# A causal mask folded into the contraction, with four column-group triangles, and later places for the attention division

## The chip, the cores and the metric

The kernel runs on one core of a Trainium2 chip. The metric is the device time of one execution in microseconds (us). The engines are TensorE (PE in the profile; PEld is its loading of weights), VectorE (DVE), ScalarE (ACT), GpSimd (POOL) and SyncE (SP), which here issues every DMA.

## The reference

Input: x [4, 256, 512] float32, 32 query heads and 8 key/value heads of 16 numbers each.

```
x = x + layernorm(attn(layernorm(x)))      # rotary q and k, causal softmax(q k^T / 4) v, then @ wo
x = x + layernorm(ffn(layernorm(x)))       # base product + bias + top-2-of-8 low-rank experts
attn: scores = q k^T / 4; scores = scores + (-inf above the diagonal); softmax; @ v; @ wo
```

## The kernel before, in words

**Attention by groups.** Work is split into 8 groups `gi` (batch `gi // 2`, half of the heads `gi % 2`), each of 4 units (one key/value head with its 4 query heads), so 32 units. q and k are held as three bfloat16 parts each, and a score is one product over 6 x 16 = 96 rows of contraction (`SROWS`). Two more rows (`TROWS` = 98) carry the negated row maximum as two bfloat16 parts against ones in k. The parts go out to DRAM scratch (`q_scr`, `k_scr`) and come back in the wanted layout into a ring of five slots (`qst`, `kst`), by `load_q` (line 344, 96 rows of 16 heads x 256 tokens, 512 bytes each) and `load_k` (line 351).

**One loop of steps, n = 0 to 44, written out for each engine.** At step n TensorE makes the scores of unit n for the maximum: `scores` (bank 0, first 128 queries against first 128 keys: one mask product, line 1045, then 4 products of 128 columns, line 1049), then `scores_t` of unit u = n - 9 (transposed scores with the maximum rows, 3 products of 512 columns, line 1091), then `scores_more` (banks 1 and 2: one mask product, line 1060, then 8 products of 128 columns, line 1065). A mask product is identity (128 x 128) times a tile of four copies of the 128 x 128 triangle, 512 columns. VectorE reduces bank 0 (line 921) and banks 1 and 2 (line 924), which frees them for step n + 1. ScalarE takes the exponentials of unit u (lines 692 and 695), GpSimd zeroes what lies above the diagonal (line 516, `affine_select`), and `attend` (line 1106) multiplies by v in four column groups of 32, in three pieces a group of 4 units: at steps n = 14 + 4 gi, and the two after it.

**After each group of 4 units** VectorE splits the maxima in two parts (lines 934, 935, at n = 4 gi + 4), TensorE turns them (`turn_max`, line 1074), ScalarE copies them (line 702), and SP puts them in the rows of q (`stack_max`, line 358). Numerators and denominators are copied from PSUM (line 276), sent by 8 DMAs (`send_out`, lines 371 and 373), the denominators inverted on VectorE (line 828), stored (line 379) and spread (line 387, `rden_bc`). Then, for batch b: `divide(b)` on GpSimd (line 488, numerators times `rden_bc`), the high copy `attn_h` (ScalarE line 633 for b = 0; VectorE line 942 for b = 1), and `attn_low_part(b)` on GpSimd (line 493). `project_out(t)` (line 1129) is the output projection of 128 tokens; for t = 2 b and 2 b + 1 it waits for `attn_low` of batch b.

**Places.** Each engine runs its own list in order, so a wait holds all that stands behind it in that list. GpSimd in the loop: the `affine_select` of u = n - 9, then at given n a residual (`residuals`, lines 503 and 508), a `divide`, an `attn_low_part`. `EARLY` = {40: 0, 43: 1} puts the steps of the first two token tiles (normalisations, residuals) in the loop; `EARLY_OUT` = {33: 0, 40: 1} puts `project_out(0)` and `(1)` there on TensorE. From tile 2 on they run after the loop (`tile_step`).

**SP** at the start: loads, `write_q(0)`, `load_q(0)`, `load_q(2)`, `write_k` (12 DMAs, line 329), `load_k(0)`, `load_k(1)`, `write_q(2)` (line 313), `load_q(1)` and so on.

Of the kernel before, what the change touches and what calls it, by code (L numbers as in the profile page):

```python
# [19 lines left out]
BF16 = mybir.dt.bfloat16  # L20
# [5 lines left out]
P = 128  # L26
# [20 lines left out]
SROWS = TERMS * HEAD_DIM  # L47
TROWS = SROWS + MAX_PARTS
RING = 5
PRING = 8  # L50
ST_LAG = 9
MAX_LAG = 6
PV_LAG = 14
STEPS = 4 * (GROUPS - 1) + PV_LAG + 3

MAX_STEP = {4 * gi + MAX_LAG - (gi == GROUPS - 1): gi for gi in range(GROUPS)}
# [6 lines left out]

EARLY_OUT = {UNITS + 1: 0, UNITS + ST_LAG - 1: 1}

# [12 lines left out]

def build(nc, x, wq, wk, wv, wo, wcat, lora_b, bias, tables, ident, maskq, iota, out):
    ctx = ExitStack()  # L80
    with ctx:
# [10 lines left out]
        def sem(name):  # L92
            return ctx.enter_context(nc.semaphore(name))
# [21 lines left out]
        ident_bf = sb("ident_bf", [P, P], BF16)  # L115
        mask_f = sb("mask_f", [P, P])
        mask_bf = sb("mask_bf", [P, REP, P], BF16)
        iota_sb = sb("iota_sb", [P, EXPERTS])
# [51 lines left out]

        q_scr = nc.dram_tensor("q_scr", [2, SROWS, GROUP_HEADS, TOKENS], BF16, kind="Internal").ap()
        k_scr = nc.dram_tensor("k_scr", [2, SROWS, KV_HEADS, HALF], BF16, kind="Internal").ap()
# [4 lines left out]
        ident_loaded = sem("ident_loaded")  # L177
        mask_loaded = sem("mask_loaded")
        wq_loaded = [sem(f"wq_loaded{g}") for g in range(2)]
        tab_loaded = sem("tab_loaded")  # L180
# [102 lines left out]
        def _(sp):  # L283
# [10 lines left out]
            sp.dma_start(wq_sb[:, :, 256:512], wq_v[:, :, 256:512]).then_inc(wq_loaded[1], 16)  # L294
            sp.dma_start(mask_f[:, :], maskq).then_inc(mask_loaded, 16)
            sp.dma_start(wo_sb[:, :, :], wo.rearrange("(r p) n -> p r n", p=P)).then_inc(late_loaded, 16)
            sp.dma_start(wcat_sb[:, :, :], wcat.rearrange("(c p) n -> p c n", p=P)).then_inc(late_loaded, 16)
# [4 lines left out]
            def write_q(i):  # L302

                half, g = SETS[i]
                dst = q_scr[g].rearrange("(s i f) h n -> i (f h) s n", s=TERMS, i=2)
# [33 lines left out]
            def load_q(gi):  # L339

                b, g = divmod(gi, 2)
                sp.wait_ge(scr_written[set_of[b // 2, g]], WRITES_Q)
                wait_ring(gi)
                sp.dma_start(qst[0:SROWS, gi % RING, :, :], q_scr[g, :, :, b * SEQ:(b + 1) * SEQ])\
                    .then_inc(qk_loaded[gi % RING], 16)
# [43 lines left out]

            write_q(0)  # L390
            load_q(0)
            load_q(2)
            for part in range(PARTS):
# [35 lines left out]
        def _(pool):  # L429
# [80 lines left out]
            for n in range(STEPS):  # L510
# [14 lines left out]
                if n in EARLY:  # L525
                    residuals(EARLY[n])
                b, r = divmod(n - PV_LAG - 12, 8)
                if r == 0 and 0 <= b < BATCH - 2:
                    divide(b)
                if r == 5 and 0 <= b < BATCH - 2:  # L530
                    attn_low_part(b)
                if n in SPLIT_WEIGHTS:
# [15 lines left out]
        def _(act):  # L548
# [127 lines left out]
            for n in range(STEPS):  # L676
# [30 lines left out]
                if n in SPLIT_WEIGHTS:  # L707
# [9 lines left out]
                    nc.scalar.copy(high, whole).then_inc(weight_high, 1)  # L717
                if n == PV_LAG + 15:
                    attn_high_part(0)
# [18 lines left out]
        def _(dve):  # L738
# [31 lines left out]
            for t in range(TILES):  # L770
# [8 lines left out]
            nc.vector.tensor_copy(ident_bf[:, :], ident_sb[:, :]).then_inc(bf_const, 1)  # L779
            nc.vector.tensor_copy(mask_bf[:, :, :], mask_f[:, :].unsqueeze(1).broadcast_to([P, REP, P]))\  # L780
                .then_inc(bf_const, 1)
# [133 lines left out]
            for n in range(STEPS):  # L915
# [43 lines left out]
        def _(pe):  # L959
# [67 lines left out]
            def scores(n):  # L1027

                gi, k = divmod(n, GROUP_KV)
                slot = gi % RING  # L1030
                if k == 0:
                    pe.wait_ge(qk_loaded[slot], 32 * (gi // RING + 1))
                if n == 0:

                    pe.wait_ge(bf_const, 2)
                    pe.wait_ge(v_ready, 2)
                    pe.wait_ge(rope_mul, 4)
                    pe.wait_ge(pool_const, 4)
                else:
                    pe.wait_ge(s0_free, n)  # L1040
                gj, r = divmod(n - MAX_LAG - 1, 4)
                if r == 0 and 0 <= gj < GROUPS:

                    pe.wait_ge(mrow_ready, gj + 1)
                nc.tensor.matmul(ps[:, 0, :], ident_bf[:, :], mask_bf[:, :, :].rearrange("p r k -> p (r k)"),  # L1045
                                 start=True, stop=False, skip_group_check=True)
                for r in range(REP):
                    h = k * REP + r
                    last = nc.tensor.matmul(ps[:, 0, r * P:(r + 1) * P], qst[0:SROWS, slot, h, 0:P],  # L1049
                                            kst[0:SROWS, slot, k, 0:P], start=False, stop=(r == REP - 1),  # L1050
                                            skip_group_check=True)
                last.then_inc(s0_psum, 1)

            def scores_more(n):

                gi, k = divmod(n, GROUP_KV)
                slot = gi % RING
                if n >= 1:
                    pe.wait_ge(s12_free, n)
                nc.tensor.matmul(ps[:, 2, :], ident_bf[:, :], mask_bf[:, :, :].rearrange("p r k -> p (r k)"),  # L1060
                                 start=True, stop=False, skip_group_check=True)
                for r in range(REP):
                    h = k * REP + r
                    for kt in range(2):
                        last = nc.tensor.matmul(ps[:, 1 + kt, r * P:(r + 1) * P], qst[0:SROWS, slot, h, P:2 * P],  # L1065
                                                kst[0:SROWS, slot, k, kt * P:(kt + 1) * P], start=(kt == 0),
                                                stop=(r == REP - 1), skip_group_check=True)
                last.then_inc(s12_psum, 1)

# [186 lines left out]
```

## Time and profile before

| | us |
|---|---|
| median of 3 runs (246.9 to 251.7) | 250.37 |
| time of the profiled execution | 249.82 |
| its span, first to last instruction | 248.1 |
| busy: PE / DVE / ACT / POOL | 205.2 / 170.8 / 135.9 / 118.6 |
| first scores (n = 0) start | 53.43 |
| last scores (n = 31) start | 136.92 |
| `project_out(2)`, the first work after the loop, starts | 173.79 |

Shares of busy time are means over stages with different limits; what a change is worth is read from the stage where it lies. The starts of `scores` in order of n, to follow the steps: 53.43, 55.46, 58.60, 61.33, 65.27 (n = 4), 67.31, 68.79, 71.63, 73.11, 75.02, 77.42, 80.26, 82.02, 84.17, 87.41, 90.38, 93.25 (n = 16), 96.11, 97.87, 101.20, 105.27 (n = 20), 108.13, 110.14, 113.28, 116.13, 118.98, 121.30, 124.27, 127.13, 129.99, 133.95, 136.92 (n = 31).

### The profile page before, as it was taken

To read this page: it belongs to the slowest core of one execution; us is meant where nothing else is said; L and a number is where in the kernel's file an instruction comes from. 1 tells how busy PE (TensorE), PEld (TensorE's weight loads), DVE (VectorE), ACT (ScalarE), POOL (GpSimd) and SP (SyncE) were. 2 spreads that over 40 slices of the span, in tenths; PEclk is the share of its full clock that TensorE was granted. 3 is DMA by queue.
4 is the path that set the end of the run, shared out by engine and by line. 5 is a ranking of instruction groups with operands and counts; after the bars stand their busy time and mean duration, and the time that the engine had idled before them with its cause. 6 is when DMAs were issued, how large, how long until landed. Compare 5 with 4: busy or idle time off the path is not lost.

```text
span 248.1 us, 3794 instructions
## 1 busy us (share of the span) xinstructions
PE 205.2 (83%) x1304; PEld 122.8 (49%) x1304; DVE 170.8 (69%) x358; ACT 135.9 (55%) x238; POOL 118.6 (48%) x93
## 2 busy tenths in 40 slices
PE   0599999997768899899996878199898989998760
PEld 0484834443444444344443241014677769887650
DVE  1882517688698877686869813215898998888875
ACT  2241513303136967778767638235376496788681
POOL 8100414544095957969418631865264354322132
PEclk9999999999999999999999999659999999999995
DMA  6996078986997008874840403210341001101113
GB/s 188 363 376 239 3 254 162 291 267 183 205 303 151 5 28 266 168 163 89 171 91 4 90 7 87 48 44 9 89 89 43 3 0 42 42 4 42 42 44 127
DMA packets 34066, 29.88 MB, mean 120 GB/s; under 512 B 3968, under 2 KB 29568, under 8 KB 34048
## 3 DMA queue, kind: packets, MB, share of 16 engines
q1 hardware_dynamic: 34048, 29.65, 44.8%
q8 instruction: 10, 0.16, 0.3%
q14 instruction: 8, 0.07, 0.1%
HBM read 17.19 MB, written 10.09 MB: 110 GB/s over the span
## 4 chain that ended last, share of the span: by engine, by line
PE 29%; DVE 21%; DMA 14%; SPq 11%; ACT 11%; issue 9%; POOL 4%; POOLq 0%; ACTq 0%; DVEq 0%
DMA region_b<-q_scr 5%; ACT L553 4%; DVE stats L749 4%; PE ps L1091 4%; PE ps L1106 3%; PE ps L1006 3%; PE ps L1154 3%; DMA q_scr<-region_c 3%; PE ps L982 3%; PE ps L996 3%; DVE nmax L924 3%; SPq L329 2%; SPq L313 2%; PE ps L1065 2%; DMA x_sb<-x 2%
## 5 line engine op out<-in xcount | busy, mean ns | idle before, releaser
L924 DVE TENSOR_REDUCE nmax<-ps 128x4 f32<-128x1024 f32 x32 | 39.1, 1223 | 10.1 <-PE ps L1065 10.0
L516 POOL TENSOR_SCALAR_AFFINE_SELECT region_a<-region_a 128x1024 f32<-128x1024 f32 x32 | 35.3, 1109 | 21.5 <-ACT region_a L695 21.2
L692 ACT ACTIVATE region_a<-ps 128x512 f32<-128x512 f32 x32 | 19.2, 600 | 27.4 <-PE ps L1091 26.8
L695 ACT ACTIVATE region_a<-ps 128x1024 f32<-128x1024 f32 x32 | 32.7, 1022 | 0.5 <-PE ps L1091 0.5
L1106 PE MATMUL ps<-region_a,v_aug 128*32 128x512 f32 x192 | 27.0, 641 | 5.2 <-POOL region_a L516 5.2
L1091 PE MATMUL ps<-region_b,kst 98*128 98x512 bf16 x96 | 27.7, 393 | 3.6 <-DMA region_b<-mrow 2.7
L996 PE MATMUL ps<-region_a,region_c 128*128 128x512 f32 x64 | 29.0, 598 | 0.0
L921 DVE TENSOR_REDUCE nmax<-ps 128x4 f32<-128x512 f32 x32 | 21.8, 682 | 7.5 <-PE ps L1049 7.2
L553 ACT ACT_TABLE_LOAD x17 | 21.8, 1283 | 1.1 <-PEq L1250 0.8
L559 ACT ACTIVATE std<-mv,eps_sb 128x1 f32<-128x1 f32 x32 | 9.4, 294 | 23.4 <-DVE mv L750 23.2
L444 POOL TENSOR_TENSOR region_a<-region_a 128x512 f32<-128x512 f32 x4 | 6.5, 1630 | 28.2 <-DVE region_a L797 28.2
L503 POOL TENSOR_TENSOR region_b<-x_sb,region_b 128x512 f32<-128x512 f32 x7 | 9.0, 1286 | 22.9 <-ACT region_b L622 22.9
L1065 PEld LDWEIGHTS ps<-kst,region_b 96*128 96x128 bf16 x256 | 17.0, 97 | 5.5
L1065 PE MATMUL ps<-kst,region_b 96*128 96x128 bf16 x256 | 19.6, 219 | 0.0
L508 POOL TENSOR_TENSOR x_sb<-x_sb,region_b 128x512 f32<-128x512 f32 x8 | 10.2, 1279 | 18.1 <-ACT region_b L622 18.1
L1045 PE MATMUL ps<-mask_bf,ident_bf 128*128 128x512 bf16 x32 | 12.4, 386 | 7.8 <-DVE nmax L921 3.5
L996 PEld LDWEIGHTS ps<-region_a,region_c 128*128 128x128 f32 x64 | 11.6, 190 | 12.8 <-issue 12.8
L797 DVE TENSOR_TENSOR region_a<-ps,region_c 128x512 f32<-128x512 f32 x16 | 9.9, 684 | 10.3 <-PE ps L982 5.5
L276 DVE COPY o_sb<-ps 128x512 f32<-128x512 f32 x6 | 4.1, 691 | 17.8 <-PE ps L1106 17.8
L1154 PE MATMUL ps<-wcat_h,xn_h 128*128 128x324 f32 x64 | 11.5, 322 | 5.6 <-ACT xn_h L639 5.5
L1091 PEld LDWEIGHTS ps<-region_b,kst 98*128 98x128 bf16 x96 | 7.6, 99 | 17.0 <-ACT region_a L695 4.3
L749 DVE BATCH_NORM_STATS2 stats<-x_sb 128x6 f32<-128x512 f32 x16 | 11.0, 688 | 7.1 <-DMA x_sb<-x 6.1
(102 smaller groups left out, 426.4 us busy)
## 6 DMA issues: line engine op xcount, KB each, us to landing
region_b<-q_scr SPq DMA_DIRECT2D x8, 768.0 KB, 6.6
q_scr<-region_c SPq DMA_DIRECT2D x8, 384.0 KB, 3.4
x_sb<-x SPq DMA_DIRECT2D x8, 256.0 KB, 5.7
q_scr<-region_c SPq DMA_DIRECT2D x8, 256.0 KB, 3.4
attn_t<-o_sb SPq DMA_DIRECT2D x32, 64.0 KB, 2.3
rden_bc<-r_scr SPq DMA_DIRECT2D x8, 256.0 KB, 3.4
out<-region_b SPq DMA_DIRECT2D x8, 256.0 KB, 2.0
kst<-k_scr SPq DMA_DIRECT2D x8, 192.0 KB, 2.9
```

The lines of the kernel that those rows point to most:

```text
L516: pool.affine_select(out=blocks, in_=blocks, compare_op=ALU.is_ge, fill=0.0, base=0, pattern=[[0, 2], [0, REP], [1, P]], channel_multiplie ...
L553: nc.scalar.activation(unused[:, k, t:t + 1], eps_sb[:, 0:1], (ACT.Exp, ACT.Sqrt)[k])
L692: nc.scalar.activation(probs[:, u % PRING, 0, :], ps[:, 3, :], ACT.Exp, scale=float(HEAD_DIM) ** -0.5).then_inc(exp_done, 1)
L695: nc.scalar.activation(probs[:, u % PRING, 1:3, :], ps[:, 4:6, :], ACT.Exp, scale=float(HEAD_DIM) ** -0.5).then_inc(exp_done, 1)
L749: link(nc.vector.bn_stats(stats[:, k, t, :], src))
L921: nc.vector.tensor_reduce(nmax[:, gi % 2, 0, heads], ps[:, 0, :].rearrange("p (r k) -> p r k", r=REP), AX.X, ALU.max, negate=True).then_in ...
L924: nc.vector.tensor_reduce(nmax[:, gi % 2, 1, heads], ps[:, 1:3, :].rearrange("p a (r k) -> p r a k", r=REP), AX.XY, ALU.max, negate=True). ...
L996: last = nc.tensor.matmul(ps[:, SET_BANKS[i][ri], :], wq_sb[:, c, col:col + P], xn_t[:, c, half * HALF:(half + 1) * HALF], start=(c == 0), ...
L1065: last = nc.tensor.matmul(ps[:, 1 + kt, r * P:(r + 1) * P], qst[0:SROWS, slot, h, P:2 * P], kst[0:SROWS, slot, k, kt * P:(kt + 1) * P], st ...
L1091: last = nc.tensor.matmul(ps[:, 3 + j, :], kst[0:TROWS, slot, k, kt * P:(kt + 1) * P], qst[0:TROWS, slot, k * REP:(k + 1) * REP, qt * P:(q ...
L1106: last = nc.tensor.matmul(ps[32 * j:32 * j + 32, 6 + qt, :], v_aug[:, 2 * b + kt, g * GROUP_KV + j, :], probs[:, u % PRING, qt + kt, :], s ...
L1154: last = nc.tensor.matmul(ps[:, 4 + 2 * (t % 2) + hf, 0:CATH], act_part[:, t % 2, c, :], w[:, c, hf * CATH:(hf + 1) * CATH], start=(term = ...
```

## The change

1. **Mask.** The 512-column mask products go. Three rows (98 to 100) are added to the contraction of the two diagonal blocks: in q a row marks the 32 queries of block j, in k it holds a large negative number for all keys of later blocks. What stays inside the four diagonal blocks of 32 is added after the scores by four products of 32 columns of the identity with a [4 x 32] tile of triangles (128 moving columns each), each in its own column group (`mask_blocks`). The off-diagonal block keeps 96 rows.
2. **What this needs.** Two DMAs of marks (3 rows each, all ring slots) between `load_q(0)` and `load_q(2)` on SP; `load_q` brings 98 rows rather than 96, two of them zeros, which one DMA in the initial loads writes to the scratch; the mask tiles get smaller.
3. **Places.** `divide(0)` 26 to 28 and `divide(1)` 34 to 37; `attn_low_part(0)` 31 to 32 and `(1)` 39 to 41; high copies 29 to 30 and 38 to 40; `project_out(0)` 33 to 34.

```diff
+BLOCKS = 4
+BLOCK = P // BLOCKS
+MROWS = TROWS + BLOCKS - 1
+DIVIDE = {28: 0, 37: 1}
+ATTN_HIGH_0, ATTN_HIGH_1, ATTN_LOW = 30, 40, {32: 0, 41: 1}
-EARLY_OUT = {UNITS + 1: 0, UNITS + ST_LAG - 1: 1}
+EARLY_OUT = {UNITS + 2: 0, UNITS + ST_LAG - 1: 1}
...
+            sp.dma_start(q_scr[:, SROWS:TROWS, :, :].rearrange("g z h n -> g z (h n)"),
+                         zero.bitcast(BF16).rearrange("(g z) n -> g z n", g=2)).then_inc(zero_written, 16)
...
-                sp.dma_start(qst[0:SROWS, gi % RING, :, :], q_scr[g, :, :, b * SEQ:(b + 1) * SEQ])\
+                if gi == 0:
+                    sp.wait_ge(zero_written, 16)
+                sp.dma_start(qst[0:TROWS, gi % RING, :, :], q_scr[g, :, :, b * SEQ:(b + 1) * SEQ])\
...
             load_q(0)
+            sp.wait_ge(pool_const, 3)
+            sp.wait_ge(xnt_psum, TILES)
+            sp.dma_start(kst[TROWS:MROWS, :, :, :], kmark.bitcast(BF16).rearrange("j (k n) -> j k n", k=GROUP_KV)
+                         .unsqueeze(1).broadcast_to([BLOCKS - 1, RING, GROUP_KV, SEQ])).then_inc(marks_loaded, 16)
+            sp.dma_start(qst[TROWS:MROWS, :, :, :], qmark.bitcast(BF16).rearrange("j (h n) -> j h n", h=GROUP_HEADS)
+                         .unsqueeze(1).broadcast_to([BLOCKS - 1, RING, GROUP_HEADS, SEQ])).then_inc(marks_loaded, 16)
             load_q(2)
...
-                b, r = divmod(n - PV_LAG - 12, 8)
-                if r == 0 and 0 <= b < BATCH - 2:
-                    divide(b)
-                if r == 5 and 0 <= b < BATCH - 2:
-                    attn_low_part(b)
+                if n in DIVIDE:
+                    divide(DIVIDE[n])
+                if n in ATTN_LOW:
+                    attn_low_part(ATTN_LOW[n])
...
-                if n == PV_LAG + 15:
+                if n == ATTN_HIGH_0:
                     attn_high_part(0)
...
-                if n == PV_LAG + 24:
+                if n == ATTN_HIGH_1:
...
+                    pe.wait_ge(marks_loaded, 32)
...
-                nc.tensor.matmul(ps[:, 0, :], ident_bf[:, :], mask_bf[:, :, :].rearrange("p r k -> p (r k)"),
-                                 start=True, stop=False, skip_group_check=True)
                 for r in range(REP):
                     h = k * REP + r
+                    nc.tensor.matmul(ps[:, 0, r * P:(r + 1) * P], qst[0:MROWS, slot, h, 0:P],
+                                     kst[0:MROWS, slot, k, 0:P], start=True, stop=False, skip_group_check=True)
+                mask_blocks(0).then_inc(s0_psum, 1)
+
+            def mask_blocks(bank):
+
+                for j in range(BLOCKS):
+                    own = slice(j * BLOCK, (j + 1) * BLOCK)
+                    last = nc.tensor.matmul(ps[own, bank, :].rearrange("p (r k) -> p r k", r=REP)[:, :, own],
+                                            ident_bf[:, own], mask_bf[:, :, :], start=False, stop=(j == BLOCKS - 1),
+                                            skip_group_check=True)
+                return last
...
+                    for kt, rows in enumerate((SROWS, MROWS)):
+                        nc.tensor.matmul(ps[:, 1 + kt, r * P:(r + 1) * P], qst[0:rows, slot, h, P:2 * P],
+                                         kst[0:rows, slot, k, kt * P:(kt + 1) * P], start=True,
+                                         stop=(kt == 0), skip_group_check=True)
+                mask_blocks(2).then_inc(s12_psum, 1)
```

## Rows read from the trace of the kernel before

**Rows 1.** Windows by stage: length, busy us (instructions) per engine, PE clock, DMA.

```profile
65.30:105.30 40.00, 34.58 (x308) 18.12 (x309) 31.88 (x40) 26.16 (x41) 29.07 (x26) 1.00 0.64 157
105.30:130.50 25.20, 24.74 (x218) 11.82 (x218) 19.14 (x25) 18.36 (x28) 13.42 (x11) 1.00 0.60 128
...
155.60:160.80 5.20, 0.02 (x1) 0.00 (x0) 1.56 (x1) 1.02 (x1) 4.91 (x4) 0.59 0.30 50
```

**Rows 2.** The chain that ended last, in order of time: start, length, what.

```profile
58.72 6.50 DMA region_b<-q_scr
...
98.86 6.37 DMA region_b<-q_scr
...
130.60 2.21 issue
...
152.41 3.32 DMA rden_bc<-r_scr
155.90 2.34 POOL attn_t L488
```

**Rows 3.** Timeline of PE and PEld, 113.2 to 116.3, part of step 23.

```profile
114.59 0.61 PE L1065 MATMUL ps<-kst,region_b 96*128 96x128 bf16 x8
115.13 1.07 PE L1106 MATMUL ps<-region_a,v_aug 128*32 128x512 f32 x8
...
115.13 0.16 PEld L1106 LDWEIGHTS ps<-region_a,v_aug 128*32 128x32 f32 x8
116.12 0.10 PEld L1045 LDWEIGHTS ps<-mask_bf,ident_bf 128*128 128x128 bf16 x1 [0.84 <-issue]
```

**Rows 4.** Same stretch, by source line: ns of one, min/median/max.

```profile
L1106 PE MATMUL ps<-region_a,v_aug x12: 592/592/617, 112.7 to 115.6; 128*32 128x512 f32 x12
...
L1065 PE MATMUL ps<-kst,region_b x8: 217/219/219, 114.6 to 115.0; 96*128 96x128 bf16 x8
```

**Rows 5.** The page's costliest groups: busy, mean ns of one, idle before.

```profile
L516 POOL TENSOR_SCALAR_AFFINE_SELECT region_a<-region_a 128x1024 f32<-128x1024 f32 x32 | 35.3, 1109 | 21.5 <-ACT region_a L695 21.2
L692 ACT ACTIVATE region_a<-ps 128x512 f32<-128x512 f32 x32 | 19.2, 600 | 27.4 <-PE ps L1091 26.8
L695 ACT ACTIVATE region_a<-ps 128x1024 f32<-128x1024 f32 x32 | 32.7, 1022 | 0.5 <-PE ps L1091 0.5
```

**Rows 6.** The page's DMA issues: count, KB each, us to landing.

```profile
region_b<-q_scr SPq DMA_DIRECT2D x8, 768.0 KB, 6.6
...
kst<-k_scr SPq DMA_DIRECT2D x8, 192.0 KB, 2.9
```

**Rows 7.** Windows around the writes of k, columns as in the first group.

```profile
40.50:48.00 7.50, 7.50 (x19) 3.39 (x18) 5.72 (x8) 2.46 (x5) 4.54 (x4) 1.00 1.18 237
```

**Rows 8.** Timeline of SP's queue, 36 to 70: start, length of the issues.

```profile
37.28 1.60 SPq L344 DMA_DIRECT2D region_b<-q_scr  x2
40.58 9.42 SPq L329 DMA_DIRECT2D k_scr<-region_c  x12
```

**Rows 9.** Timeline, VectorE and GpSimd, 130 to 143.

```profile
130.57 2.32 DVE L935 TENSOR_TENSOR nmax_p<-nmax,nmax_p 128x32 bf16<-128x32 f32 x1
...
139.37 1.10 POOL L516 TENSOR_SCALAR_AFFINE_SELECT region_a<-region_a 128x1024 f32<-128x1024 f32 x1 [1.87 <-ACT region_a L695]
...
140.15 0.35 DVE L934 CAST nmax_p<-nmax 128x32 bf16<-128x32 f32 x1
...
140.43 2.38 POOL L493 TENSOR_TENSOR attn_l<-attn_t,attn_h 128x1024 fp32r<-128x1024 f32 x1
140.54 2.32 DVE L935 TENSOR_TENSOR nmax_p<-nmax,nmax_p 128x32 bf16<-128x32 f32 x1
```

**Rows 10.** Timeline from the late division to the end of the loop.

```profile
160.83 1.94 PE L1106 MATMUL ps<-region_a,v_aug 128*32 128x512 f32 x8 [5.21 <-POOL region_a L516]
...
169.56 0.70 DVE L749 BATCH_NORM_STATS2 stats<-ps 128x6 f32<-128x512 f32 x1
...
172.09 1.29 POOL L508 TENSOR_TENSOR x_sb<-x_sb,region_b 128x512 f32<-128x512 f32 x1 [2.30 <-ACT region_b L622]
```

More of the change, by code:

```diff
@@ L76, with build @@
 MASKED = -(2.0 ** 127)
-def build(nc, x, wq, wk, wv, wo, wcat, lora_b, bias, tables, ident, maskq, iota, out):
+def build(nc, x, wq, wk, wv, wo, wcat, lora_b, bias, tables, ident, maskq, iota, qmark, kmark, zero, out):
     ctx = ExitStack()
@@ L115, in build @@
         ident_bf = sb("ident_bf", [P, P], BF16)
-        mask_f = sb("mask_f", [P, P])
-        mask_bf = sb("mask_bf", [P, REP, P], BF16)
+        mask_f = sb("mask_f", [P, BLOCK])
+        mask_bf = sb("mask_bf", [P, REP, BLOCK], BF16)
         iota_sb = sb("iota_sb", [P, EXPERTS])
@@ L168, in build @@
         ps = ctx.enter_context(nc.psum_tensor("ps", [P, 8, 512], F32))
-        q_scr = nc.dram_tensor("q_scr", [2, SROWS, GROUP_HEADS, TOKENS], BF16, kind="Internal").ap()
+        q_scr = nc.dram_tensor("q_scr", [2, TROWS, GROUP_HEADS, TOKENS], BF16, kind="Internal").ap()
         k_scr = nc.dram_tensor("k_scr", [2, SROWS, KV_HEADS, HALF], BF16, kind="Internal").ap()
@@ L178, in build @@
         mask_loaded = sem("mask_loaded")
+        zero_written = sem("zero_written")
+        marks_loaded = sem("marks_loaded")
         wq_loaded = [sem(f"wq_loaded{g}") for g in range(2)]
@@ L304, in write_q @@
                 half, g = SETS[i]
-                dst = q_scr[g].rearrange("(s i f) h n -> i (f h) s n", s=TERMS, i=2)
+                dst = q_scr[g, 0:SROWS].rearrange("(s i f) h n -> i (f h) s n", s=TERMS, i=2)
                 for ri in range(2):
@@ L779, in _ @@
             nc.vector.tensor_copy(ident_bf[:, :], ident_sb[:, :]).then_inc(bf_const, 1)
-            nc.vector.tensor_copy(mask_bf[:, :, :], mask_f[:, :].unsqueeze(1).broadcast_to([P, REP, P]))\
+            nc.vector.tensor_copy(mask_bf[:, :, :], mask_f[:, :].unsqueeze(1).broadcast_to([P, REP, BLOCK]))\
                 .then_inc(bf_const, 1)
@@ L1044, in scores @@
                     pe.wait_ge(mrow_ready, gj + 1)
-                nc.tensor.matmul(ps[:, 0, :], ident_bf[:, :], mask_bf[:, :, :].rearrange("p r k -> p (r k)"),
-                                 start=True, stop=False, skip_group_check=True)
                 for r in range(REP):
                     h = k * REP + r
-                    last = nc.tensor.matmul(ps[:, 0, r * P:(r + 1) * P], qst[0:SROWS, slot, h, 0:P],
-                                            kst[0:SROWS, slot, k, 0:P], start=False, stop=(r == REP - 1),
+                    nc.tensor.matmul(ps[:, 0, r * P:(r + 1) * P], qst[0:MROWS, slot, h, 0:P],
[6 more added lines that the diff above has]
+                                            ident_bf[:, own], mask_bf[:, :, :], start=False, stop=(j == BLOCKS - 1),
                                             skip_group_check=True)
-                last.then_inc(s0_psum, 1)
+                return last
             def scores_more(n):
@@ L1059, in scores_more @@
                     pe.wait_ge(s12_free, n)
-                nc.tensor.matmul(ps[:, 2, :], ident_bf[:, :], mask_bf[:, :, :].rearrange("p r k -> p (r k)"),
-                                 start=True, stop=False, skip_group_check=True)
                 for r in range(REP):
                     h = k * REP + r
[L1064 to L1068, printed above, removed]
+                    for kt, rows in enumerate((SROWS, MROWS)):
[3 more added lines that the diff above has]
+                mask_blocks(2).then_inc(s12_psum, 1)
             def turn_max(gi, n):
@@ L1241, with marks @@
     lora_b = arr(L0_ffn_B).transpose(0, 2, 1).reshape(EXPERTS * RANK, DIM)
-    later = np.arange(P)[None, :] > np.arange(P)[:, None]
+    later = np.arange(BLOCK)[None, :] > (np.arange(P) % BLOCK)[:, None]
+    own = np.arange(SEQ) % P // BLOCK == np.arange(BLOCKS - 1)[:, None]
+    after = np.arange(SEQ) % P // BLOCK > np.arange(BLOCKS - 1)[:, None]
+    one, far = np.uint16(0x3f80), np.uint16(0xfe80)
+    def marks(where, value, count):
+        return np.ascontiguousarray(np.tile(np.where(where, value, np.uint16(0)), (1, count))).view(np.float32)
     arrays = {
@@ L1247 @@
         "iota": np.tile(np.arange(EXPERTS, dtype=np.float32), (P, 1)),
+        "qmark": marks(own, one, GROUP_HEADS), "kmark": marks(after, far, GROUP_KV),
+        "zero": np.zeros((2 * MAX_PARTS, GROUP_HEADS * TOKENS // 2), np.float32),
     }
```

## The prediction, made blind

> **What bounds the kernel now.** I read the windows by stage first, then the chain of waits, then the timeline where the chain leaves TensorE. From 65.3 to 105.3 VectorE is busy 31.9 of 40 us and TensorE 34.6: the chain alternates between the reduction of banks 1 and 2 and their refill. From 105.3 to 130.5 TensorE is busy 24.7 of 25.2 us. Then comes a hole: from 155.6 to 160.8 TensorE does nothing, and its granted clock falls to a mean of 0.59 [rows 1]. The chain says why: the spreading of the inverses lands at 155.7, the division runs on GpSimd to 158.2, and only then come the selects that it held back, two of which TensorE waits for [rows 2, 10]. So the stage with something to win is the end of the loop, and not the masks.
>
> **Masks on TensorE: 64 products go, 256 small ones come.** A plain product of 128 columns starts every (0.61 - 0.219) / 7 = 0.056 us [rows 3, 4], so the 512 columns of a mask take about 0.22 of the stream. The new ones are bounded by the attend products. Eight of them span 1.07 us in all, and one of the second four lasts 0.592, so the second four start about 0.46 after the first: four column groups run side by side [rows 3, 4]. But entering and leaving that form costs. The eight scores before end their streaming at 114.59 + 8 x 0.056 = 115.04 and the first load of 32 columns stands at 115.13: 0.09. The second four start near 115.59 and stream about as long as the first, to 116.04 or a little less, and the next full load is at 116.12: about 0.1 [rows 3]. So four triangles in bank 0, between two kinds of full products, cost 0.09 in, some 0.08 for themselves (0.056 and small offsets), 0.1 out and 0.03 of a load that isn't hidden: 0.30 against 0.22, a loss of 0.08. In bank 2 the way out costs the same where nothing follows in groups (+0.08), but where `attend` follows, the way in is paid already and only 0.07 remains: a gain of 0.15. A TensorE-bound step with `attend` thus gains about 0.07, nine such steps from 20 on, 0.6 us. In the vector-bound steps what counts is the time from a freed bank to full scores: for banks 1 and 2 it is now 0.22 + 7 x 0.056 + 0.219 = 0.83, and will be 7 x 0.056 + 0.149 (last start to first group start) + 0.02 + 0.22 = 0.78. Fifteen steps of -0.05, some not on the chain: -0.5. Both with their doubts: -0.7 us, between -3 (the blocks nearly free) and +8 (below). The Trainium skill speaks against this part ("TensorEngine Tiling (Array Packing)", Tiling Modes: changing the tiling mode drains TensorE; Performance Considerations: about 60 cycles of overhead for a small product). By it nearly nothing is won, and the trace agrees, with the 0.09 and 0.1 above.
>
 `load_q(1)` is on the chain at 58.7 to 65.2 [rows 2], and `load_q(5)`, issued at 98.9, likewise in front of step 20 [rows 2]; the others land over 2 us before their step. So +2.2, between +0.2 and +2.2. The Trainium skill ("DMA: Bandwidth & Descriptors", section on why a DMA increments its semaphore by 16) says that a hardware-issued transfer uses the largest number of engines up to 16 that divides its outer size: 14 for 98 rows and 3 for the marks. By it the time is again 7/6.
>
> **Marks and zeros.** Two issues of some 0.6 us go in between `load_q(0)` and `load_q(2)`; SP then waits for the parts of k until 40.6, and its issues end at 38.9 now, so 1.7 us of slack hide them [rows 8]. Their 150 KB run ahead of the writes of k, in a stretch where the DMA engines are full (share 1.18, 237 GB/s [rows 7]): 150 KB and the larger loads are 0.8 us of that rate if spread over all engines, about 2.5 if on a few, and SP can't issue `load_k(0)` and `write_q(2)` before k is written. +1.0, between 0 and +2.5. The zeros go with the initial loads, 6 us before scratch is read: nothing. The wait for `marks_loaded` at step 0 comes after the load of k, which lands last: nothing. The smaller mask copy on VectorE: nothing on the chain.
>
> **`divide(0)`, 26 to 28.** It now starts as its inverses land, at 130.5, and the second split (line 935) starts at 130.57 and takes 2.32 us rather than 0.19: it gets no access until GpSimd is done. The chain runs through that [rows 2, 9]. In the new place the division follows the select of u = 19. That ends near 130.7 (its exponentials end at 129.5, 1.11 for the select [rows 5]), and the inverses are in by then. The first split waits for that select to end, as at 140.15, and then the division goes ahead of the second split, exactly as `attn_low_part(0)` does at 140.43 [rows 9]. So I expect the same stall, 0. If the split gets in first, -2.2.
>
> **`attn_low_part(0)`, 31 to 32**: no collision at 140.5, but the chain waits until 143.9 for the maxima's DMA, which SP issues after `send_out(3)`: 0. The copies at 30 and `project_out(0)` at 34: the projection (2.8 us) no longer covers the wait for the exponentials of u = 24, +0.7.
>
> **`divide(1)`, 34 to 37.** The inverses land at 155.7 as before, since they hang on SP's queue (stack, 8 sends, spread). Now the selects of u = 26 and 27 go ahead. Exponentials take 1.5 us a unit (0.60 and 1.02, the second starting 0.49 after the first), so u = 27 is done at 154.1 with the 0.7 included, and selected at 155.2. TensorE reaches the first attend of group 6 at 156.4 behind the transposed scores of u = 29, rather than at 160.83: -4.4. With no hole the clock stays up. At half clock two attend steps took 1.94 rather than 1.07 [rows 3, 10], for three steps about -2.8 with the waits. So `project_out(1)` starts at 160.9, not 168.1: -7.2. **What is late next.** GpSimd selects u = 28 to 157.0, divides to 159.4, and selects to 162.7. Then, in order, the first residual waits for a normalised tile: VectorE copies the high part of batch 1 (to 161.0), copies, inverts, and starts the statistics at 162.3; from there 2.5 us to the residual [rows 10], 1.3 for it, 2.4 for `attn_low_part(1)`, which is now behind it: 168.5. TensorE is through with the last attends at 166.5 and waits 2.0 for it. `project_out(2)` starts at 168.5, not 173.8: **-5.3**, with the turn behind it -5.6. From there the tail of 74 us is unchanged.
>
> **Sum**: -0.7 + 2.2 + 1.0 - 5.6 = -3.1 (the 0.7 is within the 5.6). Against the profiled execution, 249.82 - 3.1 = 246.7 us; the median before, 250.37, lies 0.5 higher, so 247 would do as well. I say 246.8.
>
> **Rivals.**
> (a) The loads cost by bytes and the marks are hidden: 249.8 - 0.7 + 0.2 - 5.6 = 243.8. For it: two rows are little. Against: 98 can't be cut evenly.
> (b) The second split escapes `divide(0)`: 2.2 less, 244.6. It hangs on 0.2 us between the end of a select and a landing.
> (c) The clock falls in the vector-bound steps 5 to 8. There masks are 0.43 of 1.07 us of streaming a step of 2.2 us, and are gone. At half clock a refill is 0.5 longer, over 4.5 steps +2.3: 249.1. Against: with a similar share of busy time (half) the clock fell only at 156 and after.
> (d) The end of the loop finds another bound: SP's 8 sends for group 6, or the first residual held longer, so that half of the 5.6 stays: 249.5.
> (e) Slower: the four triangles don't run side by side, since they share one moving tile and one bank. Each then takes 0.07 after the other, +0.18 a bank: 19 vector-bound steps +3.4, 12 TensorE-bound steps with two banks +4.3: 246.8 + 7.7 = 254.5. It beats the gain once four of them start more than 0.15 us apart. Against: `attend` writes one bank from four groups, side by side.
> That the change doesn't do what it says: the places are plain, so this is (d).
>
> **Chances.** Forecast 0.36, (a) 0.19, (b) 0.17, (c) 0.11, (d) 0.09, (e) 0.08. A measurement here tells about 2% from no change: faster means under 245.4, slower over 255.4. Most of (a) and (b) and a little of the forecast are faster: 0.37; slower is half of (e) and some luck: 0.06; the rest, 0.57, is within. The range leaves out (e) and the sum of (a) and (b): 242.3 to 251.0.
>
> **What would show it.** The four triangles' starts within 0.03 us; 0.30 us from the last score of bank 0 to the transposed scores; `load_q` landing 7.7 and not 6.7; step 4 some 2 us later than 65.27; line 935 once at 2.3 us rather than twice; no hole at 156 and no half clock there; `attn_low_part(1)` as what `project_out(2)` waits for. The prediction is wrong if the hole moves rather than goes, or if the column-group form costs more with such short products than behind `attend`.

## The result: slower by 3.7%

The changed kernel takes 256.65 us (median of 10 runs, 255.35 to 258.96) against 249.63 us before (10 runs, 246.36 to 251.70): ratio 1.037, 95% interval 1.031 to 1.044. The profiled execution has a span of 253.5 us. 246.8 was forecast, and 251.0 was the upper end.

The page of the changed kernel shows the reason in one line, the clock that TensorE was granted, in tenths of full speed over 40 slices of 6.3 us:

```profile
PE   0699999939778998998999698989789998998770
...
PEclk9999999997996555999999979999799999999996
```

The first line is busy shares. Before, the clock was down only around 156 to 167 us and at the very end. Now it is down for four slices in the middle of the scoring steps. The windows give the stretches (length, busy us of PE, PEld, DVE, ACT, POOL, PE clock, DMA share, GB/s):

```profile
57.70:61.10 3.40, 3.40 (x22) 1.56 (x19) 2.39 (x4) 0.69 (x2) 0.00 (x0) 0.50 0.97 332
...
69.10:78.10 9.00, 6.93 (x92) 4.43 (x92) 7.67 (x10) 2.72 (x4) 5.42 (x5) 1.00 0.95 279
78.10:102.00 23.90, 22.36 (x162) 12.10 (x162) 15.24 (x19) 12.52 (x18) 12.99 (x12) 0.50 0.16 43
```

The same steps of the kernel before, in its own windows:

```profile
65.30:74.30 9.00, 7.08 (x65) 4.26 (x65) 7.74 (x11) 2.72 (x4) 5.64 (x5) 1.00 1.09 273
...
76.00:93.00 17.00, 14.80 (x133) 7.67 (x131) 14.13 (x19) 13.76 (x22) 11.18 (x12) 1.00 0.28 58
```

From 78.1 to 102.0 TensorE runs at 1.2 GHz, and is busy 22.4 of 23.9 us: at that speed it is the bound of a stage that VectorE had bounded. In the 9 us from the start of step 4 to the fall it was busy 6.93 us, against 7.08 in the same stretch before, so the busy rows hardly differ there; what is gone is two mask products of 512 columns a step, with eight small ones of 128 columns in their place, four side by side. The fall is no matter of one execution: the mean granted clock is 0.897 to 0.925 in the twelve executions with a clock on record, against 0.967 in the profiled execution before.

Where the time went, by the first reduction of bank 0 in each step (start before, start after, us):

| step | before | after | later by |
|---|---|---|---|
| 0 | 54.08 | 57.53 | 3.5 |
| 4 | 65.93 | 69.75 | 3.8 |
| 8 | 74.21 | 78.11 | 3.9 |
| 15 | 91.04 | 102.92 | 11.9 |
| 28 | 127.78 | 138.89 | 11.1 |
| 31 | 137.57 | 150.31 | 12.7 |
| `project_out(2)` | 173.79 | 179.09 | 5.3 |
| end of span | 248.1 | 253.5 | 5.4 |

So there are three terms: +3.8 at the start, +8.0 in steps 8 to 15, and -7.4 at the end of the loop. Small ones lie between (-0.8 in steps 15 to 28, +1.6 at steps 29 to 31, where the clock is down for another 3.4 us from 146.4). The -7.4 is more than the places are worth (5.6 below), since a late step 31 is caught up in part on the way to `project_out(2)`: with the masks changed and the old places (`e2_masks`) it is 12.8 us late at step 31 and 11.4 at `project_out(2)`.

### The profile page after: what moved, and what is told of

The parts are those of the page before. It is cut to its first block, busy times and chain, and to the rows that moved or that the text cites. A ratio compares the mean times of both kernels' runs of the same rounds, so it can differ in the third digit from the quotient of the medians.

```text
span 253.5 us, 4184 instructions
## 1 busy us (share of the span) xinstructions
PE 215.2 (85%) x1496; PEld 130.7 (52%) x1496; DVE 169.3 (67%) x358; ACT 136.6 (54%) x238; POOL 118.8 (47%) x93
## 4 chain that ended last, share of the span: by engine, by line
PE 49%; DVE 17%; DMA 11%; ACT 9%; issue 6%; SPq 4%; POOL 3%; ACTq 0%; POOLq 0%
PE ps L1114 7%; PE ps L1014 6%; PE ps L1177 6%; PE ps L1152 5%; DMA region_b<-q_scr 5%; PE ps L1129 5%; PE ps L1088 5%; DMA q_scr<-region_c 4%; PE ps L1024 3%; ACT L571 3%; DVE stats L767 3%; PE ps L1000 3%; PE ps L1074 3%; PE ps L1066 3%; SPq L324 2%
## 5 line engine op out<-in xcount | busy, mean ns | idle before, releaser
L1114 PE MATMUL ps<-region_b,kst 98*128 98x512 bf16 x96 | 30.8, 429 | 1.5 <-ACT region_a L713 1.1
L1014 PE MATMUL ps<-region_a,region_c 128*128 128x512 f32 x64 | 30.2, 617 | 0.0
L939 DVE TENSOR_REDUCE nmax<-ps 128x4 f32<-128x512 f32 x32 | 21.8, 682 | 11.8 <-PE ps L1074 11.4
L1088 PE MATMUL ps<-kst,region_b 96*128 96x128 bf16 (+1 forms) x256 | 23.9, 245 | 1.9 <-DVE nmax L942 1.7
L1088 PEld LDWEIGHTS ps<-kst,region_b 96*128 96x128 bf16 (+1 forms) x256 | 19.7, 111 | 10.6 <-DVE nmax L942 5.0
L1066 PEld LDWEIGHTS ps<-kst,region_b 101*128 101x128 bf16 x128 | 8.6, 106 | 30.2 <-issue 15.4
L1066 PE MATMUL ps<-kst,region_b 101*128 101x128 bf16 x128 | 14.2, 241 | 11.5 <-DMA kst<-k_scr 4.1
L527 POOL TENSOR_TENSOR x_sb<-x_sb,region_b 128x512 f32<-128x512 f32 x8 | 10.2, 1280 | 18.4 <-ACT region_b L640 18.4
L1014 PEld LDWEIGHTS ps<-region_a,region_c 128*128 128x128 f32 x64 | 11.8, 194 | 13.2 <-issue 12.8
L600 ACT CAST region_c<-region_a 128x512 bf16<-128x512 f32 x8 | 4.8, 620 | 22.3 <-DVE region_a L823 21.3
L1074 PE MATMUL ps<-mask_bf,ident_bf 128*32 128x128 bf16 x256 | 16.3, 244 | 0.0
```

The lines of the kernel that those rows point to most:

```text
L939: nc.vector.tensor_reduce(nmax[:, gi % 2, 0, heads], ps[:, 0, :].rearrange("p (r k) -> p r k", r=REP), AX.X, ALU.max, negate=True).then_in ...
L1014: last = nc.tensor.matmul(ps[:, SET_BANKS[i][ri], :], wq_sb[:, c, col:col + P], xn_t[:, c, half * HALF:(half + 1) * HALF], start=(c == 0), ...
L1066: nc.tensor.matmul(ps[:, 0, r * P:(r + 1) * P], qst[0:MROWS, slot, h, 0:P], kst[0:MROWS, slot, k, 0:P], start=True, stop=False, skip_group ...
L1074: last = nc.tensor.matmul(ps[own, bank, :].rearrange("p (r k) -> p r k", r=REP)[:, :, own], ident_bf[:, own], mask_bf[:, :, :], start=Fals ...
L1088: nc.tensor.matmul(ps[:, 1 + kt, r * P:(r + 1) * P], qst[0:rows, slot, h, P:2 * P], kst[0:rows, slot, k, kt * P:(kt + 1) * P], start=True, ...
L1114: last = nc.tensor.matmul(ps[:, 3 + j, :], kst[0:TROWS, slot, k, kt * P:(kt + 1) * P], qst[0:TROWS, slot, k * REP:(k + 1) * REP, qt * P:(q ...
```

## What the changed kernel's rows show of the parts

**The small products, at full clock.** Timeline of TensorE, one step with `attend` and the start of the next, after:

```profile
127.33 0.40 PE L1066 MATMUL ps<-kst,region_b 101*128 101x128 bf16 x4
127.66 0.24 PE L1074 MATMUL ps<-mask_bf,ident_bf 128*32 128x128 bf16 x4
127.83 0.82 PE L1114 MATMUL ps<-region_b,kst 98*128 98x512 bf16 x3
128.49 0.63 PE L1088 MATMUL ps<-kst,region_b 96*128 96x128 bf16 x8
129.04 0.24 PE L1074 MATMUL ps<-mask_bf,ident_bf 128*32 128x128 bf16 x4
129.11 1.03 PE L1129 MATMUL ps<-region_a,v_aug 128*32 128x512 f32 x8
130.07 0.40 PE L1066 MATMUL ps<-kst,region_b 101*128 101x128 bf16 x4
```

L1074 are the triangles. Four of them last 0.24 together and each 0.23, so they start within 0.01 us: the column groups do run side by side. Bank 0, from the first score to the transposed scores, takes 127.83 - 127.33 = 0.50 us, against 0.44 before (113.28 to 113.72). In front of `attend` the triangles cost 0.07. The step is 130.07 - 127.33 = 2.74 us against 2.86 before. The two masks of 512 columns in such a step were thus replaced nearly even, as worked out: a gain of 0.12 a step where 0.07 was forecast.

**The start.** SP's queue after, to be held against [rows 8] (start, length of the issues):

```profile
37.00 0.91 SPq L357 DMA_DIRECT2D region_b<-q_scr  x1
38.02 0.78 SPq L407 DMA_DIRECT2D kst<-kmark  x1
38.85 0.26 SPq L409 DMA_DIRECT2D region_b<-qmark  x1
39.20 0.81 SPq L357 DMA_DIRECT2D region_b<-q_scr  x1
40.29 13.45 SPq L340 DMA_DIRECT2D k_scr<-region_c  x12
```

The marks and loads are issued in time, before 40.3. But the twelve issues of the writes of k take 13.45 us rather than 9.42: SP is held in the first two of them, for 2.68 and 3.77 us, where the first took 1.43 before and most take about 0.6. I had counted that queue as a delay of landings, and not as a hold on SP. TensorE then waits 4.06 us for k ahead of step 0 (0.28 before), and at 57.7 its clock falls for 3.4 us, the first line of the windows above. The loads themselves last no longer on the chain than they did before [rows 2]:

```profile
62.80 6.29 DMA region_b<-q_scr
...
110.50 6.15 DMA region_b<-q_scr
```

## The experiments

Where one run is named, its profiled time is given; starts of steps are those of the reduction of bank 0, as in the table.

**The places alone** (`e1_places`, and again in five rounds, `e9_places_again`): the kernel before, with these lines of the change.

```diff
+DIVIDE = {28: 0, 37: 1}
+ATTN_HIGH_0, ATTN_HIGH_1, ATTN_LOW = 30, 40, {32: 0, 41: 1}
-EARLY_OUT = {UNITS + 1: 0, UNITS + ST_LAG - 1: 1}
+EARLY_OUT = {UNITS + 2: 0, UNITS + ST_LAG - 1: 1}
...
```

> The kernel before with the new places alone (divisions, copies, low parts, second projection), masks and loads as before. Theory: the places are the good part and masks, marks and clock cost the rest; the hole at 156 goes, project_out(2) starts 4 to 6 us earlier, time 243.5 to 246. Rival: the places gain nothing by themselves (what GpSimd no longer holds back, the held low part gives back): within 1 us of before.

> The new places alone once more, in five rounds, since the first interval was wide. Theory: 5 to 7 us faster than before (ratio 0.972 to 0.980), the hole at 156 gone. Rival, by which the first look was luck: ratio 0.99 or more.

Measured: 243.79 us (4 runs; before 249.85), and 244.53 us (6 runs; before 249.86), ratio 0.980, interval 0.971 to 0.990. The interval of the first, 0.942 to 1.019, was too wide to tell. The hole is gone (GpSimd and TensorE of the second run, end of the loop):

```profile
156.63 2.37 POOL L492 TENSOR_TENSOR attn_t<-attn_t,rden_bc 128x1024 f32<-128x1024 f32 x1
158.95 3.63 POOL L520 TENSOR_SCALAR_AFFINE_SELECT region_a<-region_a 128x1024 f32<-128x1024 f32 x3
164.58 1.28 POOL L512 TENSOR_TENSOR x_sb<-x_sb,region_b 128x512 f32<-128x512 f32 x1 [1.99 <-ACT region_b L625]
165.82 2.34 POOL L497 TENSOR_TENSOR attn_l<-attn_t,attn_h 128x1024 fp32r<-128x1024 f32 x1
```

```profile
163.57 2.78 PE L1109 MATMUL ps<-region_a,v_aug 128*32 128x512 f32 x24
168.22 1.19 PE L1132 MATMUL ps<-wo_h,attn_h 128*128 128x512 f32 x4 [1.87 <-POOL attn_l L497]
```

The division (L492) runs with nobody waiting. Then the select of the last units, the wait for the first residual, and the low part behind it, for which `project_out(2)` (L1132) waits 1.87 us. It starts at 168.22, 5.6 earlier than before; forecast were 168.5 and a wait of 2.0.

**Masks, marks and loads alone** (`e2_masks`): the changed kernel with the old places.

```diff
-DIVIDE = {28: 0, 37: 1}
+DIVIDE = {26: 0, 34: 1}
-ATTN_HIGH_0, ATTN_HIGH_1, ATTN_LOW = 30, 40, {32: 0, 41: 1}
+ATTN_HIGH_0, ATTN_HIGH_1, ATTN_LOW = 29, 38, {31: 0, 39: 1}
-EARLY_OUT = {UNITS + 2: 0, UNITS + ST_LAG - 1: 1}
+EARLY_OUT = {UNITS + 1: 0, UNITS + ST_LAG - 1: 1}
```

> The changed kernel with the old places, so masks, marks and 98-row loads alone. Theory: start-up late by about 3.9 us at step 4, half clock for over 15 us in steps 8 to 15 costing about 8, little else: 257 to 263. Rival, by which the new places brought the low clock: no long half-clock stretch before step 16 and 252 to 255.

Measured: 262.06 us (4 runs), ratio 1.059, interval 1.025 to 1.094. Of all kernels here its median is the highest: 5.4 us above the changed kernel, about what the places were worth by themselves. The clock falls just the same:

```profile
75.80:103.10 27.30, 25.32 (x190) 13.61 (x188) 17.39 (x21) 13.42 (x19) 15.36 (x14) 0.50 0.19 55
```

So the places did not bring it; they hide part of what the masks cost.

**No masks at all** (`e7_nomask`): the kernel before without its mask products; the maximum is then over all keys of a row, and the selects still leave out the later keys.

```diff
-                nc.tensor.matmul(ps[:, 0, :], ident_bf[:, :], mask_bf[:, :, :].rearrange("p r k -> p (r k)"),
-                                 start=True, stop=False, skip_group_check=True)
...
-                nc.tensor.matmul(ps[:, 2, :], ident_bf[:, :], mask_bf[:, :, :].rearrange("p r k -> p (r k)"),
-                                 start=True, stop=False, skip_group_check=True)
...
```

> The kernel before without its 64 mask products: the maximum is then over all keys of a row (the softmax itself stays causal by the selects). No column groups, no marks, 96-row loads. Theory that the missing columns alone let the clock fall: a long half-clock stretch between steps 5 and 15, and step 16 later than 93.3 or equal in spite of less work. Rival, by which changing the tiling mode or the late start does it: full clock throughout these steps and step 16 at 91 to 93.

Measured: 249.78 us (4 runs; before 248.30, 7 runs), no difference that these runs tell. In its profile the clock is at half from 61.0 to 64.4, from 67.8 to 81.5 and from 91.7 to 95.1:

```profile
67.80:81.50 13.70, 11.62 (x77) 7.66 (x76) 11.45 (x16) 4.96 (x8) 8.48 (x7) 0.50 0.94 231
81.50:91.70 10.20, 7.14 (x70) 3.95 (x68) 9.03 (x12) 8.78 (x14) 8.76 (x8) 1.00 0.02 5
```

All four executions have a mean clock of 0.920 to 0.926, against 0.954 to 0.973 in the seven before. Step 0 starts at 54.16 as before, and step 16 at 97.23 rather than 93.90: 3.3 us later with 64 products fewer, of which 1.1 stand already at step 4. This kernel has no column groups until `attend` begins at step 14, no marks and no 98-row loads, so none of these is needed for a fall. Taking columns out of TensorE is enough. But it is not shown that this alone makes the fall as long and as dear as in the changed kernel: here it lasts 13.7 us and the steps from 4 to 16 take 2.2 us more than before, against 23.9 us and 8.0 there. What the triangles or the later start add to it stays open. The later start by itself brings no such fall: in `e6_marks` below, with the masks as before, step 4 is 2.7 us late and the clock is full from 60.6 to 159.6.

**Fillers** (`e4_filler`): the changed kernel with two products of 512 columns added in each of steps 0 to 13, after `scores` and after `scores_more`, into a bank that nobody reads then.

```diff
+            def filler(n):
+                slot, k = n // GROUP_KV, n % GROUP_KV
+                nc.tensor.matmul(ps[:, 7, :], kst[0:SROWS, slot, k, 0:P],
+                                 qst[0:SROWS, slot, k * REP:(k + 1) * REP, 0:P], start=True, stop=True)
...
                     scores(n)
+                if n < PV_LAG:
+                    filler(n)
...
                     scores_more(n)
+                if n < PV_LAG:
+                    filler(n)
```

> The changed kernel with two products of 512 columns added in each of steps 0 to 13, into bank 7, which nobody reads then. They add work and leave the output alone. Theory that the missing mask columns let the clock fall in the vector-bound steps: the granted clock stays full from step 5 to 15, the steps 8 to 15 take about 17 us rather than 25, time 248 to 250. Rival, by which the changes of tiling mode or the late start slow these steps: the added work makes it slower still, 257 to 260.

Measured: 251.16 us (4 runs), 5.5 less than the changed kernel for 28 products more. Ratio to before 1.018, interval 0.997 to 1.038, a little above the forecast 248 to 250. In the profiled execution, the fastest of the four, the clock is full from 61.1 to 242.0:

```profile
61.10:242.00 180.90, 161.25 (x1319) 100.29 (x1317) 135.52 (x293) 119.06 (x199) 97.48 (x75) 1.00 0.33 86
```

Step 15 comes at 97.78, not 102.92, though step 4 is 0.5 later. From step 8 to 15 it takes 18.1 us, against 24.8 in the changed kernel and 16.8 before; from step 4 to 8 the fillers cost 1.0 (9.4 against 8.4). Over the four executions the mean clock is 0.955 to 0.983, against 0.897 to 0.925 without fillers, so most of the fall is gone in all four. The kernel with the new places alone is still 6.6 us faster (244.53).

**98-row loads alone** (`e5_rows98`) and **marks alone** (`e6_marks`), each added to the kernel before, and no product changed. The first edit here is the main line of that of the loads, the second of that of the marks (zeros, which nothing reads).

```diff
...
-                sp.dma_start(qst[0:SROWS, gi % RING, :, :], q_scr[g, :, :, b * SEQ:(b + 1) * SEQ])\
+                sp.dma_start(qst[0:TROWS, gi % RING, :, :], q_scr[g, :, :, b * SEQ:(b + 1) * SEQ])\
...
```

```diff
             load_q(0)
+            sp.wait_ge(pool_const, 3)
+            sp.wait_ge(xnt_psum, TILES)
+            sp.dma_start(kst[TROWS:MROWS, :, :, :], kmark.bitcast(BF16).rearrange("j (k n) -> j k n", k=GROUP_KV)
+                         .unsqueeze(1).broadcast_to([3, RING, GROUP_KV, SEQ])).then_inc(marks_loaded, 16)
+            sp.dma_start(qst[TROWS:MROWS, :, :, :], qmark.bitcast(BF16).rearrange("j (h n) -> j h n", h=GROUP_HEADS)
+                         .unsqueeze(1).broadcast_to([3, RING, GROUP_HEADS, SEQ])).then_inc(marks_loaded, 16)
             load_q(2)
...
```

> The kernel before, with q loads of 98 rows and the zeros in scratch, and nothing else. Theory that the odd row count puts a load on fewer engines, so that it lands later and the writes behind it too: step 4 starts 2 to 3 us later than 65.27. Rival, by which only the marks cost at the start: step 4 within 0.5 us of 65.27.

> The kernel before, with the two DMAs of marks between the first two q loads, whose rows no product reads. Theory: the 8 KB packets on three engines hold the writes of k by 1 us or so, step 4 at 66.0 to 66.5. Rival, by which the marks are the main cost of the start-up: step 4 at 68 or later.

Measured, in one execution each: with the loads step 0 is at 55.90 and step 4 at 67.47 (+1.5), step 20 at 106.89 (+1.0), time 251.48. With the marks step 0 is at 57.70 and step 4 at 68.64 (+2.7), time 250.22. Both were at odds with what I expected of them: less for the loads, more for the marks. Nor does all of it reach the end: `project_out(2)` starts at 174.95 with the loads (+1.2) and at 173.58 with the marks (-0.2), so with the old places the marks' delay is caught up by then. The issues of the writes of k, first with the loads, then with the marks:

```profile
40.80 11.28 SPq L332 DMA_DIRECT2D k_scr<-region_c  x12
```

```profile
40.20 13.11 SPq L331 DMA_DIRECT2D k_scr<-region_c  x12
```

Before they took 9.42 [rows 8]. In the marks kernel one issue alone lasts 4.99 us, from 42.44 to 47.43, and one of the changed kernel 3.77 us, from 43.02 to 46.79. The raw packets of the changed kernel suggest why: the 15 packets of 8 KB of the q marks run from 42.3 to 46.4, mostly two or three at a time, each for 0.4 to 0.9 us, and in the marks kernel from 42.5 to 46.9; both issues end 0.4 to 0.5 us after the last of them. A transfer behind them that uses all engines is held too: in the marks kernel 11 of the 16 parts of `load_q(2)` land by 47.2, as all of them did before, but the last at 50.40. The Trainium skill has a rule for the number of engines ("DMA: Bandwidth & Descriptors", the section on the semaphore's 16): it is the largest up to 16 that divides the outer size, 3 for 3 rows and 14 for 98. The trace agrees for both, by the landings that each transfer counts on its semaphore: 3 for each of the marks, 14 for a load of 98 rows, 16 for one of 96. But the share of 7 rows takes no 7/6 of the time: from issue to landing the loads of 98 rows on the chain take 5.9 to 6.9 us in the two kernels that have them there (`after` and `e5_rows98`), those of 96 rows before 6.4 and 6.5.

**Marks later** (`e3_marks_late`): the changed kernel with the two DMAs of the marks, and the two waits ahead of them, behind the writes of k.

```diff
             load_q(0)
+            load_q(2)
+            for part in range(PARTS):
+                for half in range(2):
+                    write_k(part, half)
             sp.wait_ge(pool_const, 3)
             sp.wait_ge(xnt_psum, TILES)
...
-            load_q(2)
-            for part in range(PARTS):
-                for half in range(2):
-                    write_k(part, half)
             load_k(0)
```

> The changed kernel with the two DMAs of marks issued behind the writes of k rather than ahead of the second q load. Theory that the marks fill three DMA engines and hold the writes of k: step 4 starts 3 to 4 us earlier than 69.13 of the changed kernel. Rival, by which the 98-row loads do it: step 4 stays at 68 to 69. The clock and all after it as in the changed kernel, so 252 to 254 or 256.

```profile
40.37 10.25 SPq L340 DMA_DIRECT2D k_scr<-region_c  x12
50.72 0.41 SPq L411 DMA_DIRECT2D kst<-kmark  x1
51.17 0.27 SPq L413 DMA_DIRECT2D region_b<-qmark  x1
51.49 0.84 SPq L364 DMA_DIRECT2D kst<-k_scr  x2
52.42 4.53 SPq L324 DMA_DIRECT2D q_scr<-region_c  x6
61.81 0.88 SPq L357 DMA_DIRECT2D region_b<-q_scr  x1
```

A miss: step 4 at 68.86, only 0.9 earlier, where 3 to 4 were expected. The issues of the writes of k end 3.1 us earlier (50.6 rather than 53.7), but now the marks stand ahead of the writes of q: from their last issue's end, 56.95, to the load that waits for them, 61.81, it takes 4.9 us, where it was 2.7 before (56.01 to 58.72). The delay was moved. Time 256.95 us as the median of 4 runs that lie far apart (252.43, 254.21, 259.68, 260.47), so no difference from the changed kernel is shown, with the half clock from 74.7 for 27 us.

**Split loads** (`e8_split_load`): the changed kernel with 96 rows and 2 rows in separate DMAs.

```diff
-                sp.dma_start(qst[0:TROWS, gi % RING, :, :], q_scr[g, :, :, b * SEQ:(b + 1) * SEQ])\
+                sp.dma_start(qst[0:SROWS, gi % RING, :, :], q_scr[g, 0:SROWS, :, b * SEQ:(b + 1) * SEQ])\
+                    .then_inc(qk_loaded[gi % RING], 16)
+                sp.dma_start(qst[SROWS:TROWS, gi % RING, :, :], q_scr[g, SROWS:TROWS, :, b * SEQ:(b + 1) * SEQ])\
                     .then_inc(qk_loaded[gi % RING], 16)
...
-                    pe.wait_ge(qk_loaded[slot], 32 * (gi // RING + 1))
+                    pe.wait_ge(qk_loaded[slot], 48 * (gi // RING + 1))
```

> The changed kernel with each q load cut in two DMAs, 96 rows and the 2 rows of zeros. Theory of the odd row count: step 4 starts some 2 to 3 us earlier than 69.13 of the changed kernel. Rival: SP's extra issues and nothing won, step 4 at 69 or later.

Measured, in one execution: step 4 at 71.37, later by 1.6, and 257.73 us, so the theory failed. The repair is worse than the fault: a DMA of two rows is once more a narrow one (it counts 2 landings), and its second issue takes 2.59 us.

**Fillers and late marks** (`e11_filler_late`): the edits of `e4_filler` and `e3_marks_late` together.

> The changed kernel with both repairs: filler products in steps 0 to 13 and the marks behind the writes of k. Theory that the two costs are separate: full clock from step 5 on and step 16 about 1 us earlier than with the filler alone (100.53 by the first reduction), time 249 to 250.5. Rival: no sum, 251 or more.

Measured: 252.42 us (5 runs), ratio 1.013, interval 1.005 to 1.022. No sum: no gain in time from the marks' place is seen. Its profiled execution took 261.57 us and was left out of the comparison; there the clock fell in spite of the fillers:

```profile
77.50:111.60 34.10, 33.47 (x215) 16.93 (x216) 18.39 (x22) 14.69 (x21) 15.12 (x14) 0.50 0.14 39
```

The other four had a mean clock of 0.953 to 0.968, about as before the change (0.956 to 0.974). So the fillers hold the clock in most executions, and not safely.

**Second division alone** (`e12_second_only`): the kernel before, places of batch 1 new, those of batch 0 old.

```diff
+DIVIDE = {26: 0, 37: 1}
+ATTN_HIGH_0, ATTN_HIGH_1, ATTN_LOW = 29, 40, {31: 0, 41: 1}
```

> The kernel before with the places of batch 1 alone (division at 37, high copy at 40, low part at 41); those of batch 0 and the first projection as before. Theory that the division of batch 1 is the whole gain: 243 to 245, as with all places. Rival, by which the places of batch 0 carry a part: 246 to 248.

Measured: 243.97 us (4 runs), `project_out(2)` at 168.34. As far as these runs tell, the places of batch 1 are the whole gain.

**Low part at step 39** (`e10_places_39`): the kernel of `e9_places_again`, with the low part ahead of the first residual.

```diff
-ATTN_HIGH_0, ATTN_HIGH_1, ATTN_LOW = 30, 40, {32: 0, 41: 1}
+ATTN_HIGH_0, ATTN_HIGH_1, ATTN_LOW = 30, 39, {32: 0, 39: 1}
```

> The new places, with the second high copy and the second low part at step 39, so ahead of the first residual on GpSimd. Theory that project_out(2) waits 1.8 us for the low part because it stands behind the residual's wait: the wait falls to under 0.5 and the time by another 1 to 1.5 us. Rival: the select of the last unit, now behind the low part, holds the last attends by as much, nothing won.

```profile
161.74 2.78 PE L1109 MATMUL ps<-region_a,v_aug 128*32 128x512 f32 x24 [1.35 <-POOL region_a L520]
164.45 1.20 PE L1132 MATMUL ps<-wo_h,attn_h 128*128 128x512 f32 x4
```

Both theories hold in part. The wait of `project_out(2)` is gone, and 1.35 us of it is now a wait of the last attends for the select behind the low part. The profiled span is 238.5 against 240.4, the medians 244.17 against 244.53: not told apart. Either of the two is about 5.5 us faster than the kernel before, and about 12 faster than the changed one.

## Why the prediction was wrong, by its own steps

- **Masks on TensorE, -0.7.** As a count of TensorE time it was right: side by side, 0.07 and 0.06 as worked out, 0.12 a step gained where 0.07 was forecast. From step 16 to 28 the changed kernel gains 0.7. But in the vector-bound steps 4 to 8, at full clock in both kernels, nothing came (8.36 us against 8.28), where a gain of 0.05 a step was forecast.
- **The step that failed is the clock, rival (c), at which the sum has no term.** The prediction named the cause (0.43 of 1.07 us of streaming gone in the steps 5 to 8), and gave it 0.11 and 2.3 us. It cost 8.0. The chance was too low: I set a busy share beside that of the one fall in the trace, though the busy rows count each product to its end and hardly differ between the two kernels (6.93 and 7.08 of 9 us). The place was wrong: I ended the cost where the transposed products join, at step 9. The clock was still full through steps 4 to 8, fell at 78.1, as step 8 began to be reduced, and stayed at half for 23.9 us, to step 14. (In `e7_nomask` it did fall in the steps named, from 67.8 to 81.5.) The price of a step was too low with it: 0.5 us was for one refill, while at half clock the steps behind 8 are TensorE-bound, with three transposed products of 512 columns in each, and the seven from 8 to 15 took 1.1 us more apiece. That removing the columns is enough for a fall is shown by `e7_nomask`, and that giving columns back ends most of it by `e4_filler` (6.7 of the 8.0). Why it then stays down so long while TensorE is busy over 90% isn't shown by any run.
- **Loads with 98 rows, +2.2.** Mis-sized in the right direction: +1.5 at step 4 and +1.0 at step 20 with the loads alone. The mechanism was wrong: the loads do run in shares of 7 rows on 14 engines, but those on the chain last 6.29 and 6.15 us, not 7.7. What is late is SP, held in the issues behind them (11.28 us for the writes of k, against 9.42).
- **Marks, +1.0 (0 to 2.5).** Alone they cost 2.7. That SP's slack hides their issues was right for the marks' own; the writes of k behind them were held for 3.7 us more. Together with the loads the two cost 3.8 at step 4, less than their sum of 4.2. The prediction named three engines for the marks as the page's rule, but took a value near that of the bytes over all engines. That the two terms of the start, 3.2 in the sum, came near the 3.8 measured is luck: one was too high by a wrong mechanism, the other too low.
- **`divide(0)`, 0.** Right as far as these runs tell (the places of batch 1 alone give as much as all of them), and by the mechanism given: the first split waits for the select, the division goes ahead of the second split (VectorE, changed kernel):

```profile
141.53 0.37 DVE L952 CAST nmax_p<-nmax 128x32 bf16<-128x32 f32 x1
141.94 2.29 DVE L953 TENSOR_TENSOR nmax_p<-nmax,nmax_p 128x32 bf16<-128x32 f32 x1
```

- **`divide(1)`, -5.6.** Right in each link that was looked at: hole, full clock, the low part as next in line. In the changed kernel `project_out(2)` waits 1.9 us for it, as in `e9_places_again`. There the gain is 5.6 us at that point and 5.3 in the medians.
- **The range** had rival (e) outside it and (c) inside it at 249.1. Had (c) been priced to where the low clock ends, the sum would have been 246.8 + 8 = 254.8, slower than before and outside the range.

## What to carry to other kernels

Products that look like waste on TensorE can be what holds its clock up, as here, in a stage where another engine sets the pace: before taking columns out of such a stage, ask what it would cost at 1.2 GHz all the way to its end, and not only in the steps that get lighter. A small transfer with few rows is not small for those behind it; it fills few engines, and the queue that issues was held here for as long as they worked. And when a change has two parts, measure them apart: here one was worth 5 us and the other cost 12.

## What the runs showed that I had not expected

- With 64 products taken out of the kernel before and nothing put in, step 16 came 3.3 us later, and the whole kernel was not faster by more than these runs can tell.
- Once down to 1.2 GHz, the granted clock stayed there for 23.9, 27.3 and 34.1 us in three kernels with TensorE busy 93 to 98% of the time (changed, `e2_masks`, `e11_filler_late`), and for 13.7 us at 85% in `e7_nomask`. The only long fall in the kernel before lasted 10.2.
- Behind 150 KB of marks in 30 packets SP stood in a single issue for 4.99 us (`e6_marks`; 3.77 in the changed kernel), against some 0.6 for such an issue otherwise.
- A load of 98 rows uses 14 engines and one of 96 rows 16, and yet on the chain the first took 5.9 to 6.9 us, against 6.4 and 6.5 for the second before.
